# Transposing the normalised rows with the crossbar DMA instead of TensorE

## The chip, the cores and the metric

One core of a Trainium2 chip runs the kernel. The metric is the device time of one execution in microseconds (us), a median over runs; the lower the better. A core has TensorE (PE: matmuls and transposes, written to PSUM; PEld is its weight load), VectorE (DVE), ScalarE (ACT), GpSimd (POOL) and SyncE (SP, which here only issues DMAs). Each engine runs its own instructions in order, and they meet through semaphores.

## What is computed

128 graphs of 128 nodes with 256 features pass through two graph networks, each behind a layer norm and a ReLU, each with a residual. The first has three layers of masked attention and a feed-forward part, the second is one attention without a feed-forward part:

```python
for l in range(3):                                   # first network
    si, sj = x @ attn_w[l, :d], x @ attn_w[l, d:]
    scores = leaky(si[:, :, None] + sj[:, None, :] + attn_b[l])     # slope 0.2
    attn = softmax(where(mask, scores, -inf))
    h = layernorm(x + attn @ x, g1[l], beta1[l])
    ff = gelu(h @ W1[l] + b1[l]) @ W2[l] + b2[l]     # 256 -> 1024 -> 256
    x = layernorm(h + ff, g2[l], beta2[l])
...
out = x + elu(attention(relu(layernorm(x))))         # second network
```

## The kernel before, in words

Four graphs at a time make a group (GB = 4, T = 512 rows in all); there are 32 groups. A group passes three stages, one for each layer, so there are 96 stages; those of four groups are interleaved (stage k is layer (k % 12) // 4 of slot k % 4, twelve stages to an iteration). All engines run the same sequence of windows, one for each stage. Window k holds the feed-forward part of stage k, spread over eight steps, and around it what other stages need: the scores and softmax of stage k + 2, the aggregation, first norm and transposition of stage k + 1, the second norm of stage k - 1, and a third of the second network for an older group. Which third is the phase: in phase 1 its norm and score products, in phase 2 its scores and exponentials, in phase 0 its transposed probabilities and the product with hl, in two halves through one PSUM bank psT. In the first windows there is no second network yet.

Step m on the engines: TensorE computes hidden block m (`ffn1`, L428, six matmuls of 512 columns into psH) and adds hidden block m - 2 to the output (`ffn2`, L442, twelve matmuls of 256 columns into psY). ScalarE computes gelu m from psH twice (L565): as f16 into ghi, and as f32 back into psH. VectorE takes the difference of both, glo (L677). The last two blocks of `ffn2` are computed in the first two steps of the next window. So a matmul of `ffn2` in step m waits for glo m - 2, and a matmul of `ffn1` for glo m - 3, which frees one of three psH banks. "gelu m" and "glo m" below mean those of hidden block m.

Matrices are multiplied as two f16 parts, high and low. What is multiplied with W1 must have features on the partitions, so the normalised rows n (yb, f32, nodes on the partitions; the gains g1 are folded into W1) are turned:

- VectorE writes yb at step 3 (L775, semaphore n_ok), from the aggregation in the two PSUM banks psG.
- TensorE turns it at the end of step 4: eight f32 transposes of 128x128 (L513) into psG.
- ScalarE copies both banks at step 5, after gelu 5, to hth, the high part (L613).
- VectorE subtracts it from psG at step 5, after glo 5: htl, the low part (L817).
- `ffn1` of the next window reads hth and htl.

GpSimd computes the small columns of the norms and whole-tile operations of 1,024 columns: rb = yb * g1 + beta1 (L922, L925), xs = rr * g2 (L930), then + beta2 (L938), and sums for the output. The aggregation of stage k + 1 reads xs of stage k - 3. `junk` is a tile into which score products are written and which nobody reads. SyncE issues loads and stores at the start of its window, each behind the semaphore that frees its buffer.

## Time and profile before

| what | value |
|---|---|
| median of 3 runs | 2686.01 us (2685.63 to 2686.47) |
| the profiled execution | 2684.77 us, span 2683.0 us |
| TensorE clock over the span | 0.973 of full |
| TensorE busy | 2500.6 us, 93% |
| ScalarE, VectorE, GpSimd busy | 2036.4, 2039.7, 1620.9 us |
| the chain that ended last | TensorE 68%, VectorE 14%, ScalarE 12% |
| DMA queue of SyncE | 76.45 MB, 9.2% of 16 engines |

The span runs from the first to the last instruction; the profiled execution's own time is 1.8 us longer and lies 1.2 us below the median. In the rows, `out<-in` names the tiles written and read; a bracket at a row's end is the idle time of the engine before it and what ended it; `x4` says that equal instructions in a row are merged. Windows begin where the first `ffn1` matmul of a stage starts.

### The profile page before, as it was taken

Reading aid. Unit: us, or ns where it says so; the run is one execution under the profiler, and the core shown is the slowest. Engines: PE = TensorE matmul, PEld = TensorE weight load, DVE = VectorE, ACT = ScalarE, POOL = GpSimd, SP = SyncE. Lnnn points to the kernel's source line nnn. Section 1 sums busy time; section 2 is a strip of 40 time slices with the busy share of each in tenths; the row PEclk is TensorE's granted clock in tenths of the full one; section 3 lists DMA queues with packets and bytes.
Section 4 is the critical chain, followed back from the end, with each engine's and each line's share of the span. In section 5 each row is a group of like instructions: output and inputs, shape, how many; then the busy total and the mean of one; then the engine's idle time right before and its main releaser. Section 6 shows DMA issues by size and latency. Waiting matters only on the chain.

```text
span 2683.0 us, 52619 instructions
## 1 busy us (share of the span) xinstructions
PE 2500.6 (93%) x16775; PEld 1784.5 (67%) x16872; DVE 2039.7 (76%) x7288; ACT 2036.4 (76%) x4298; POOL 1620.9 (60%) x1617
## 2 busy tenths in 40 slices
PE   2899999999999999999999999999999999999962
PEld 2677766776667676766667766776766676776641
DVE  3777787778878787778877787877877788877753
ACT  2577778778787887778887888778887878878753
POOL 2355666557765676566765667555765657555662
PEclk7799999999999999999999999999999999999985
DMA  5100010001100020001100011000110001000000
GB/s 171 32 1 1 25 48 5 9 29 52 36 13 13 17 69 21 13 29 32 47 15 9 29 52 38 13 5 25 53 37 13 29 29 45 21 9 28 21 28 32
DMA packets 96571, 80.07 MB, mean 30 GB/s; under 512 B 8208, under 2 KB 94992, under 8 KB 96272
## 3 DMA queue, kind: packets, MB, share of 16 engines
q1 hardware_dynamic: 96272, 76.45, 9.2%
q8 instruction: 143, 2.34, 0.4%
q14 instruction: 156, 1.28, 0.2%
HBM read 59.66 MB, written 16.78 MB: 28 GB/s over the span
## 4 chain that ended last, share of the span: by engine, by line
PE 68%; DVE 14%; ACT 12%; issue 4%; POOL 1%; SPq 1%; DMA 0%; DVEq 0%; another core or an unknown queue 0%; POOLq 0%; ACTq 0%
PE psH L428 27%; PE psY L442 26%; PE psG L412 5%; DVE junk L661 3%; PE psG L513 2%; DVE glo L677 2%; ACT psH L565 2%; PE psT L406 2%; DVE st L649 2%; PE psT L498 2%; DVE yb L775 2%; ACT e L558 2%; PE psT L399 2%; ACT L565 2%; ACT le L558 2%
## 5 line engine op out<-in xcount | busy, mean ns | idle before, releaser
L442 PE MATMUL psY<-w2h,ghi 128*128 128x256 f16 x3072 | 837.7, 273 | 19.4 <-DVE glo L677 11.7
L565 ACT ACTIVATE ghi<-psH,b1col 128x512 f16<-128x512 f32 x768 | 532.9, 694 | 424.4 <-PE psH L428 423.2
L442 PE MATMUL psY<-w2l,ghi 128*128 128x256 f16 x3072 | 837.4, 273 | 0.0
L442 PE MATMUL psY<-w2h,glo 128*128 128x256 f16 x3072 | 837.3, 273 | 0.0
L677 DVE TENSOR_TENSOR glo<-psH,ghi 128x512 f16<-128x512 f32 x768 | 527.9, 688 | 369.1 <-ACT psH L565 368.7
L428 PE MATMUL psH<-hth,w1h 128*128 128x512 f16 x1536 | 582.6, 379 | 10.4 <-DVE glo L677 4.3
L428 PE MATMUL psH<-htl,w1h 128*128 128x512 f16 x1536 | 582.6, 379 | 0.0
L428 PE MATMUL psH<-hth,w1l 128*128 128x512 f16 x1536 | 582.6, 379 | 0.0
L565 ACT ACTIVATE psH<-psH,b1col 128x512 f32<-128x512 f32 x768 | 511.5, 666 | 0.0
L442 PEld LDWEIGHTS psY<-w2h,ghi 128*128 128x128 f16 x3072 | 300.5, 98 | 126.1 <-DVE glo L677 25.5
L442 PEld LDWEIGHTS psY<-w2l,ghi 128*128 128x128 f16 x3072 | 300.6, 98 | 101.7
L442 PEld LDWEIGHTS psY<-w2h,glo 128*128 128x128 f16 x3072 | 300.6, 98 | 34.8
L859 POOL TENSOR_SCALAR ln<-mv 128x4 f32<-128x4 f32 x160 | 38.3, 240 | 410.5 <-DVE mv L655 405.6
L428 PEld LDWEIGHTS psH<-hth,w1l 128*128 128x128 f16 x1536 | 150.4, 98 | 181.5 <-issue 0.6
L922 POOL TENSOR_TENSOR rb<-yb,rows 128x1024 f32<-128x1024 f32 x96 | 226.4, 2359 | 37.2 <-DVE yb L775 37.1
L925 POOL TENSOR_TENSOR rb<-rb,rows 128x1024 f32<-128x1024 f32 x96 | 226.1, 2355 | 7.5
L428 PEld LDWEIGHTS psH<-htl,w1h 128*128 128x128 f16 x1536 | 150.4, 98 | 109.5 <-issue 0.3
L428 PEld LDWEIGHTS psH<-hth,w1h 128*128 128x128 f16 x1536 | 150.3, 98 | 106.7 <-DVE glo L677 5.1
L544 ACT ACTIVATE rr<-rr,ln 128x256 f32<-128x256 f32 x384 | 199.4, 609 | 3.5 <-POOL ln L866 3.5
L889 POOL TENSOR_SCALAR kcol<-scol,abk 128x4 f32<-128x4 f32 x96 | 29.3, 305 | 284.8 <-DVE scol L661 284.5
L412 PE MATMUL psG<-xs,pts 128*128 128x256 f32 x768 | 184.1, 383 | 1.5
L861 POOL TENSOR_TENSOR ln<-ln,mhalf 128x4 f32<-128x4 f32 x160 | 177.2, 1108 | 13.3
(95 smaller groups left out, 4526.9 us busy)
## 6 DMA issues: line engine op xcount, KB each, us to landing
xin<-in_x_dram SPq DMA_DIRECT2D x32, 512.0 KB, 4.1
x<-in_x_dram SPq DMA_DIRECT2D x32, 512.0 KB, 5.4
out_dram<-ob SPq DMA_DIRECT2D x32, 512.0 KB, 3.3
adjin<-in_adj_dram SPq DMA_DIRECT2D x32, 256.0 KB, 4.2
adj<-in_adj_dram SPq DMA_DIRECT2D x32, 256.0 KB, 2.9
glo<-in_L_gnn_W_dram SPq DMA_DIRECT2D x3, 1024.0 KB, 4.9
ghi<-in_L_gnn_W_dram SPq DMA_DIRECT2D x3, 1024.0 KB, 5.3
rows<-in_L_gnn_g_dram SPq DMA_DIRECT2D x2, 384.0 KB, 5.1
```

The costliest lines, as they stand in the source:

```text
L399: pe.matmul(psT[:, b * P:(b + 1) * P], cols[:, b:b + 1].broadcast_to((P, P)), ident[:], start=(b == 0), stop=False, is_transpose=True, ski ...
L412: last = pe.matmul(psG[b // 2][:, b % 2 * D:(b % 2 + 1) * D], pt[:, b, :], vals[:, b, :], start=True, stop=True)
L428: last = pe.matmul(psH[hid(k, m)][:], w[:, l, c, m * P:(m + 1) * P], t[h][:, c, :], start=(n == 0), stop=(n == 3 * KD - 1))
L442: last = pe.matmul(psY[b // 2][:, b % 2 * D:(b % 2 + 1) * D], g[:, c, b * P:(b + 1) * P], w[:, l, c, :], start=(c == 0 and n == 0 and b % ...
L544: last = act.activation(dst[:, b, :], src[:, b, :], func, bias=ln[:, 3, b:b + 1], scale=ln[:, 1, b:b + 1])
L558: last = act.activation(e[:, b, :], v[:, b, :], ACT.Exp, bias=neg[:, b:b + 1], scale=-1.0, accum_out=sums[:, b:b + 1])
L565: last = act.activation(dst, psH[hid(k, m)][:], ACT.Gelu, bias=b1col[:, layer(k), m:m + 1], scale=1.0 / WSCALE)
L661: last = dve.tensor_tensor_reduce(junk[:, h * GB + b, :], src[:, b, :], ws[h], KINK if h else 1.0, 0.0, ALU.mult, ALU.add, cols[:, h * GB ...
L677: dve.tensor_tensor(glo[:, m, :], psH[hid(k, m)][:], ghi[:, m, :], ALU.subtract).then_inc(g_ok, 1)
L861: pool.tensor_tensor(ln[:, 1, :], ln[:, 0, :], mhalf[:], ALU.pow).then_inc(s, 1)
L922: pool.tensor_tensor(rb[h][:], yb[:], rows[:, l, 0:1, :].broadcast_to((P, GB, D)), ALU.mult).then_inc(rb_ok, 1)
L925: pool.tensor_tensor(rb[h][:], rb[h][:], rows[:, l, 1:2, :].broadcast_to((P, GB, D)), ALU.add).then_inc(rb_ok, 1)
```

## The change

n is no longer turned on TensorE. It is split into high and low part first, with nodes on the partitions, and each part is turned by a DMA that transposes 2-byte elements on its way through a crossbar.

- ScalarE, at step 3 after gelu 3, copies yb to nhl[0] as f16 (the high part, n_hi), and then copies yb in two halves into the PSUM banks psG (n_back), which VectorE has just finished reading.
- VectorE, at step 4 before glo 4, subtracts nhl[0] from psG into nhl[1] (n_lo).
- SyncE, at the end of its window, issues a transposing DMA from nhl[0] to hth behind n_hi, and one from nhl[1] to htl behind n_lo.
- TensorE waits for both landings (hth_in, htl_in) before the first matmul of the next window. So does VectorE, since `junk` now lies over nhl and its score products come first in a window.
- GpSimd adds beta2 for layers 0 and 1 one window later, after the small columns of the first norm.

The residual rb is computed from yb as before. The diff, without the declarations of semaphores:

```diff
@@ tiles @@
-        junk = sb("junk", [2 * GB, D], BF16)
+        nhl = sb("nhl", [2, KD, GB, P], F16)
+        junk = nhl[:].rearrange("p i c b d -> p (i c b d)").bitcast(BF16).rearrange("p (n d) -> p n d", d=D)
@@ SyncE @@
+            def turn_n(it, k):
+                for i, (dst, ready, landed) in enumerate(((hth, n_hi, hth_in), (htl, n_lo, htl_in))):
+                    sp.wait_ge(ready, stage(it, k, i + 1, i + 1))
+                    apart(sp)
+                    sp.dma_start_transpose(dst[k % 2][:].rearrange("p c (b i) -> p (c b) i", i=P),
+                                           nhl[:, i].rearrange("p c b d -> p (c b d)")).then_inc(landed, 16)
...
+                if has(it, k + 1):
+                    turn_n(it, k + 1)
@@ TensorE @@
                 if m == 0:
-                    pe.wait_ge(h_lo, stage(it, k, 2, 2))
+                    pe.wait_ge(hth_in, stage(it, k, 16, 16))
+                    pe.wait_ge(htl_in, stage(it, k, 16, 16))
...
-                    if step == 4 and has(it, k + 1):
-                        pe.wait_ge(n_ok, stage(it, k + 1, 1, 1))
-                        for c, ps in enumerate(psG):
-                            for b in range(GB):
-                                last = pe.transpose(ps[:, b * P:(b + 1) * P], yb[:, b, c * P:(c + 1) * P], ident[:])
-                            last.then_inc(nt_ps, 1)
@@ ScalarE @@
+                    if step == 3 and has(it, k + 1):
+                        act.wait_ge(n_ok, stage(it, k + 1, 1, 1))
+                        act.activation(nhl[:, 0].rearrange("p c b d -> p b c d"),
+                                       yb[:].rearrange("p b (c d) -> p b c d", d=P), ACT.Copy).then_inc(n_hi, 1)
+                        for pr, ps in enumerate(psG):
+                            act.activation(ps[:], flat(yb[:, 2 * pr:2 * pr + 2, :]), ACT.Copy).then_inc(n_back, 1)
...
-                    if step == 5 and has(it, k + 1):
-                        for c, ps in enumerate(psG):
-                            act.wait_ge(nt_ps, stage(it, k + 1, 2, c + 1))
-                            act.activation(hth[(k + 1) % 2][:, c, :], ps[:], ACT.Copy).then_inc(h_hi, 1)
@@ VectorE @@
+                if has(it, k):
+                    dve.wait_ge(hth_in, stage(it, k, 16, 16))
+                    dve.wait_ge(htl_in, stage(it, k, 16, 16))
                 for step in range(MF):
...
+                    if step == 4 and has(it, k + 1):
+                        dve.wait_ge(n_hi, stage(it, k + 1, 1, 1))
+                        for pr, ps in enumerate(psG):
+                            dve.wait_ge(n_back, stage(it, k + 1, 2, pr + 1))
+                            hi, lo = (nhl[:, i, :, 2 * pr:2 * pr + 2].rearrange("p c b d -> p b c d") for i in range(2))
+                            dve.tensor_tensor(lo, ps[:].rearrange("p (b c d) -> p b c d", c=KD, d=P), hi,
+                                              ALU.subtract).then_inc(n_lo, 1)
...
-                    if step == 5 and has(it, k + 1):
-                        for c, ps in enumerate(psG):
-                            dve.wait_ge(h_hi, stage(it, k + 1, 2, c + 1))
-                            dve.tensor_tensor(htl[(k + 1) % 2][:, c, :], ps[:], hth[(k + 1) % 2][:, c, :],
-                                              ALU.subtract).then_inc(h_lo, 1)
@@ GpSimd @@
+                if has(it, k - 2) and layer(k - 2) < L - 1:
+                    s = (k - 2) % SLOTS
+                    pool.wait_ge(x_ok, stage(it, k - 2, 2, 1))
+                    pool.tensor_tensor(xs[s][:], xs[s][:], rows[:, layer(k - 2), 3:4, :].broadcast_to((P, GB, D)),
+                                       ALU.add).then_inc(x_ok, 1)
...
-                    else:
-                        pool.tensor_tensor(xs[s][:], xs[s][:], rows[:, l, 3:4, :].broadcast_to((P, GB, D)),
-                                           ALU.add).then_inc(x_ok, 1)
```

On ScalarE, in the middle of a phase 2 window, the order before is:

```order
L565 ACTIVATE ghi<-psH,b1col 128x512 [waits ffn1_ps]
L565 ACTIVATE psH<-psH,b1col 128x512
L565 ACTIVATE ghi<-psH,b1col 128x512 [waits ffn1_ps]
L565 ACTIVATE psH<-psH,b1col 128x512
L544 ACTIVATE rr<-rr,ln 128x256 [waits ln2_small]
L544 ACTIVATE rr<-rr,ln 128x256 x3
L565 ACTIVATE ghi<-psH,b1col 128x512 [waits ffn1_ps]
L565 ACTIVATE psH<-psH,b1col 128x512
L613 ACTIVATE hth<-psG 128x512 [waits nt_ps] x2
L565 ACTIVATE ghi<-psH,b1col 128x512 [waits ffn1_ps]
L565 ACTIVATE psH<-psH,b1col 128x512
```

The ghi rows are gelu 3, 4, 5 and 6. The same place in the changed kernel (L573 is gelu, L552 the normalisation of rr):

```order
L573 ACTIVATE ghi<-psH,b1col 128x512 [waits ffn1_ps]
L573 ACTIVATE psH<-psH,b1col 128x512
L617 ACTIVATE nhl<-yb 128x4x2x128 [waits n_ok]
L620 ACTIVATE psG<-yb 128x512 x2
L573 ACTIVATE ghi<-psH,b1col 128x512 [waits ffn1_ps]
L573 ACTIVATE psH<-psH,b1col 128x512
L552 ACTIVATE rr<-rr,ln 128x256 [waits ln2_small]
L552 ACTIVATE rr<-rr,ln 128x256 x3
L573 ACTIVATE ghi<-psH,b1col 128x512 [waits ffn1_ps]
L573 ACTIVATE psH<-psH,b1col 128x512
```

Two copies have left the place between gelu 5 and gelu 6, and three have come in between gelu 3 and gelu 4.

On VectorE, from yb (step 3) to the end of a window without the second network, before:

```order
L775 TENSOR_SCALAR yb<-psG,mv,ln 128x256 [waits ln1_small,rb_ok]
L775 TENSOR_SCALAR yb<-psG,mv,ln 128x256 x3
L677 TENSOR_TENSOR glo<-psH,ghi 128x512 [waits gelu_ok] x3
L817 TENSOR_TENSOR htl<-psG,hth 128x512 [waits h_hi] x2
L677 TENSOR_TENSOR glo<-psH,ghi 128x512 [waits gelu_ok]
```

and in the changed kernel, to the first row of the next window, where L687 is glo, L828 is the scaled identity added to the probabilities, and L671 is a score product into junk, which is shown under the name nhl:

```order
L788 TENSOR_SCALAR yb<-psG,mv,ln 128x256 x3
L687 TENSOR_TENSOR glo<-psH,ghi 128x512 [waits gelu_ok]
L796 TENSOR_TENSOR nhl<-psG,nhl 128x2x2x128 [waits n_back,n_hi]
L796 TENSOR_TENSOR nhl<-psG,nhl 128x2x2x128 [waits n_back]
L687 TENSOR_TENSOR glo<-psH,ghi 128x512 [waits gelu_ok] x3
L828 SCALAR_TENSOR_TENSOR pts<-ident,rsum,psT 128x128 [waits agg_ps,pt_ps,probs]
L828 SCALAR_TENSOR_TENSOR pts<-ident,rsum,psT 128x128 x3
L687 TENSOR_TENSOR glo<-psH,ghi 128x512 [waits gelu_ok]
L671 ISA nhl,scol<-rr,rows 128x256 [waits n2_ok,score_cols,htl_in,hth_in]
```

The two subtractions stand between glo 3 and glo 4 and no longer after glo 5, and the first score product of a window waits for the landings.

## Rows read from the trace of the kernel before

The columns of the timeline are start, duration, engine, line, operation, tiles and shapes. After the length of a stretch, rows 2 have the busy times (and counts) of PE, PEld, DVE, ACT and POOL, then TensorE's clock, the DMA share and GB/s.

**Rows 1.** the page's busy line: busy us (share) x instructions

```profile
PE 2500.6 (93%) x16775; PEld 1784.5 (67%) x16872; DVE 2039.7 (76%) x7288; ACT 2036.4 (76%) x4298; POOL 1620.9 (60%) x1617
```

**Rows 2.** busy us by stretch: plain, phase 1, 2, 0

```profile
214.65:239.18 24.53, 24.48 (x171) 17.48 (x170) 17.75 (x61) 17.93 (x36) 13.33 (x14) 1.00 0.01 1
1386.64:1412.28 25.64, 24.84 (x170) 17.33 (x169) 20.77 (x79) 20.86 (x41) 15.79 (x16) 1.00 0.04 12
1412.28:1438.05 25.77, 25.30 (x175) 17.98 (x174) 18.16 (x68) 20.45 (x48) 15.46 (x15) 1.00 0.07 22
1438.05:1464.75 26.70, 26.65 (x183) 19.39 (x181) 21.38 (x76) 19.90 (x41) 14.59 (x17) 1.00 0.00 1
```

**Rows 3.** timeline of ScalarE, phase 2, gelu 4 to gelu 6

```profile
1430.22 0.69 ACT L565 ACTIVATE ghi<-psH,b1col 128x512 f16<-128x512 f32 x1
...
1434.46 1.10 ACT L613 ACTIVATE hth<-psG 128x512 f16<-128x512 f32 x2
1435.42 0.72 ACT L565 ACTIVATE ghi<-psH,b1col 128x512 f16<-128x512 f32 x1
```

**Rows 4.** timeline, phase 2: glo 5 and its first reader

```profile
1434.59 0.69 DVE L677 TENSOR_TENSOR glo<-psH,ghi 128x512 f16<-128x512 f32 x1 [2.41 <-ACT psH L565]
...
1436.74 0.27 PE L442 MATMUL psY<-w2h,ghi 128*128 128x256 f16 x1
```

**Rows 5.** timeline, a plain window: transposes, glo 5, its reader

```profile
230.05 1.04 PE L513 MATMUL psG<-ident,yb 128*128 128x128 f32 x8
230.93 0.38 PE L428 MATMUL psH<-hth,w1h 128*128 128x512 f16 x1
...
234.78 0.69 DVE L677 TENSOR_TENSOR glo<-psH,ghi 128x512 f16<-128x512 f32 x1 [2.41 <-ACT psH L565]
...
237.87 0.27 PE L442 MATMUL psY<-w2h,ghi 128*128 128x256 f16 x1
```

**Rows 6.** timeline, phase 1: glo 5 and its first reader

```profile
1407.78 0.69 DVE L677 TENSOR_TENSOR glo<-psH,ghi 128x512 f16<-128x512 f32 x1 [2.41 <-ACT psH L565]
...
1410.97 0.27 PE L442 MATMUL psY<-w2h,ghi 128*128 128x256 f16 x1
```

**Rows 7.** timeline, phase 0: ob copies, next user of psT

```profile
1454.24 0.84 ACT L620 ACTIVATE ob<-psT,lrinv 128x256 f32<-128x256 f32 x2
...
1456.93 0.38 PE L498 MATMUL psT<-hl,lpts 128*128 128x256 f32 x1
```

**Rows 8.** timeline, phase 2: glo 3, TensorE waiting for it

```profile
1430.34 0.69 DVE L677 TENSOR_TENSOR glo<-psH,ghi 128x512 f16<-128x512 f32 x1 [2.74 <-ACT psH L565]
...
1431.09 0.28 PE L442 MATMUL psY<-w2h,ghi 128*128 128x256 f16 x1 [0.42 <-DVE glo L677]
```

**Rows 9.** groups by shape: busy us, mean ns | idle us before

```profile
L513 PE MATMUL psG<-ident,yb 128*128 128x128 f32 x768 | 102.0, 276 | 26.5 <-DVE yb L775 26.5
...
L606 ACT ACTIVATE ea<-ea 128x1024 f32<-128x1024 f32 x32 | 33.3, 1042 | 0.0
...
L538 ACT ACTIVATE ghi<-ghi 128x2048 f32<-128x2048 f32 x3 | 5.7, 1905 | 26.0 <-DMA ghi<-in_L_gnn_W_dram 26.0
```

**Rows 10.** timeline: start of the first window; hl after loads

```profile
88.40 1.97 PE L513 MATMUL psG<-ident,yb 128*128 128x128 f32 x8 [4.16 <-DVE yb L775]
...
92.01 0.58 PE L428 MATMUL psH<-hth,w1h 128*128 128x512 f16 x1 [0.79 <-DVE htl L817]
...
1308.85 0.60 ACT L544 ACTIVATE hl<-x,ln 128x256 f32<-128x256 f32 x1 [0.48 <-POOL ln L866]
```

**Rows 11.** DMA issues (KB each, us to landing); SyncE's timeline

```profile
adjin<-in_adj_dram SPq DMA_DIRECT2D x32, 256.0 KB, 4.2
adj<-in_adj_dram SPq DMA_DIRECT2D x32, 256.0 KB, 2.9
...
b1raw<-in_L_gnn_b_dram SPq DMA_DIRECT2D x3, 4.0 KB, 6.3
...
2.39 5.67 SPq L323 DMA_DIRECT2D b1raw<-in_L_gnn_b_dram  x3
```

More of the change, by code:

```diff
@@ L246, in graph_networks_kernel @@
         n_ok = sem("n_ok")
-        nt_ps = sem("nt_ps")
-        h_hi = sem("h_hi")
-        h_lo = sem("h_lo")
+        n_hi = sem("n_hi")
+        n_lo = sem("n_lo")
+        n_back = sem("n_back")
+        hth_in = sem("hth_in")
+        htl_in = sem("htl_in")
         rb_ok = sem("rb_ok")
@@ L931, in window @@
                                        rows[:, l, 2:3, :].broadcast_to((P, GB, D)), ALU.mult).then_inc(x_ok, 1)
-                    pool.wait_ge(x_ok, stage(it, k - 1, 2, 1))
                     if l == L - 1:
+                        pool.wait_ge(x_ok, stage(it, k - 1, 2, 1))
                         g = (k - 1) // PER * SLOTS + s
```

## The prediction

> **What bounds the kernel now.** I read the page first. TensorE is busy for 93% of the span, and no other engine reaches 77% [rows 1]. So one would expect work taken off TensorE to come off the time. Then I cut the span at the first hidden-layer matmul of each window (a window is one pass of the code, 96 in all; eight steps each), because stages with different limits hide in an average. The four kinds of window [rows 2] are: without the second network, called plain here, 24.53 us (11 of them); with it, 25.64 (phase 1), 25.77 (phase 2) and 26.70 us (phase 0), 28 of each; one more is the last. In a plain one, 24.48 of 24.53 us are TensorE's. In phases 1 and 2 it idles 0.80 and 0.47 us.
>
> Next the groups of instructions with the idle time before them, and last the timelines, to see how far TensorE is from waiting where it does not wait. In a phase 2 window ScalarE runs gelu 3, gelu 4, the four rr normalisations, gelu 5, the two hth copies and gelu 6 with no gap [rows 3]. ScalarE, idle 24% of the span, has no idle time in just the stretch into which the change puts more. The glo of step 5 ends at 1434.59 + 0.69 = 1435.28, and the matmul that needs it starts at 1436.74 [rows 4]: slack 1.46 us. I call this number the slack of a window, and read the smallest after step 3 in each kind:
> - plain: 234.78 + 0.69 = 235.47, needed at 237.87: 2.40 us [rows 5]
> - phase 1: 1407.78 + 0.69 = 1408.47, needed at 1410.97: 2.50 [rows 6]
> - phase 2: 1.46 [rows 4]
> - phase 0: not a glo but the ob copy, which frees psT for the second half of the attention product: 1454.24 + 0.84 = 1455.08, needed at 1456.93: 1.85 [rows 7]. Of the four phase 0 windows of an iteration, read the same way, two others have 1.63 and 1.82, and one is bound by glo 5 with 1.48.
>
> Even when TensorE does wait for a glo, it starts 0.06 us after its end (1430.34 + 0.69 to 1431.09, [rows 8]); so a slack can be eaten down to 0.06.
>
> **TensorE: eight transposes go.** As rows they last 276 ns each [rows 9], but they are pipelined: in a plain window the eight start at 230.05 and the next matmul at 230.93 [rows 5], so 0.88 us a window, and with the wait for yb (26.5 us in all [rows 9], nearly all of it in phase 1) that is 96 x 0.88 + 26.5 = 111 us. This is what the change could give if TensorE alone set the time.
>
> **ScalarE: the price.** Removed at step 5: two hth copies, 1434.46 to 1435.42, so 0.96 us [rows 3]. Added, but at step 3, ahead of gelu 4: one copy of 1,024 columns SBUF to SBUF and two of 512 columns SBUF to PSUM. No row has these forms. Nearest is the 1,024-column exponential, 1042 ns [rows 9]. Consecutive copies overlap by about 0.13 us (the two hth run 1.10 us but the next starts after 0.96), so 0.91. For the copies to PSUM I take the pitch of the hth copies, 0.48 each. Sum I = 0.91 + 0.95 = 1.86 us, delaying gelu 4, the normalisations and gelu 5. Bounds: columns alone cost (1905 - 1042) / 1024 = 0.84 ns [rows 9], so 2,048 columns at least 1.73; with no overlap at all 1.04 + 1.10 = 2.14. I take 1.86 as it comes from copies without bias. From gelu 6 on only 1.86 - 0.96 = 0.9 is left, where slack is 4 us.
>
> **Each window's sum** is the later of two: TensorE earlier by what it lost, or the delayed release, I + 0.06 - slack.
> - plain: 1.86 + 0.06 - 2.40 = -0.48, x11 = -5.3
> - phase 1: -0.58 (the 0.88 and the yb wait are both gained, then mostly given back), x28 = -16.2
> - phase 2: +0.46, x28 = +12.9. Here TensorE already waits for glo 3, which the removal doesn't move, so it gains nothing even before gelu 4.
> - phase 0: +0.29, +0.07, +0.10, +0.44, mean 0.22, x28 = +6.3
>
> Together -2.3 us. These shifts add over windows, as ScalarE waits for TensorE again at gelu 7 and 0.
>
> **VectorE.** Two subtractions of 128x512 out of PSUM go and two of the same size come, earlier; glo has this form too and takes 0.69 us [rows 4]. They wait for the copies back, and glo 4 queues behind them; but the last ends about 0.75 us after the last copy, while gelu 4, two instructions on, ends 1.2 us after it. So they cost nothing; without that cover they would hold glo 4 up by what they last, at most 1.4 us a window. Behind the new wait at the window's start are the eight score products and glo 0.
>
> **GpSimd: beta2 later.** L938 leaves the end of a window and is run after the next window's ln1, where GpSimd otherwise waits for statistics; its reader, the aggregation, comes two windows later. I cost it at nothing. In one window of an iteration, the one after the loads, hl already waits for GpSimd [rows 10]; there the rr product follows the normalisation, delayed by 1.86, and the lateness passes through hl, kink and the exponentials. I estimate 0.7 us there, x7 = +5; that is a reading of the chain, bounds 0 and 1.4.
>
> **SyncE and the crossbar.** The two transposing DMAs, 256 KB each, are issued at the end of SyncE's window code, behind loads and a store in the same queue; those were released early in the window, microseconds ahead. A load behind a transpose waits for n_lo, mid-window, and had its own release later than that. No transpose is in the trace of before. What they must meet: in phase 2, gelu 4 stood at 1430.22 [rows 3]; copies end 2.00 later, low part ready at +2.72 = 1432.94; the next window starts at 1438.05 + 0.46 = 1438.51. So 5.6 us from low part ready to landed; phase 1 and the plain windows give 5.6 too (67 windows), phase 0 7.9. Nearest rows: 256 KB lands in 2.9 us by one row and in 4.2 by another, and 4 KB cut into 1,024 pieces in 6.3 [rows 11]. I take 4.2, the slower of the two of this size, so hidden with 1.4 us to spare; at 6.3 it costs 0.7 x 67 = 47 us. Below nothing it can't be, since nothing waits for more than a landing.
>
> The first window has no cover: yb is ready just before 88.40 and TensorE starts at 92.01 [rows 10], 3.7 us; now 1.86 + 0.14 + 0.7 + 4.2 = 6.9, so +3.2.
>
> The Trainium skill, in DMA: Bandwidth & Descriptors, Latency and other measured facts, gives 261 GB/s for a transposing DMA, by which 256 KB takes an estimated 1.0 us beyond the fixed part; by that the forecast stands. In VectorE: DVE Perf Modes, The three transpose paths, it gives 1309 ns for one 128x128 block on the crossbar; if eight blocks went one after another, one DMA would be an estimated 10.5 us, the two 21, and the change would cost over a millisecond. No run here shows either yet.
>
> **Sum against the profiled execution:** 2684.8 - 2.3 + 5 + 3.2 = 2690.7. The median of the runs is 1.2 us above it, so 2692 us, about 0.2% slower. I take 0.2%, 5.4 us, as what can be told from no change.
>
> **Rivals.**
> 1. The copies are cheaper than I say: faster. Its place is ScalarE between gelu 3 and 4; its price 94 us for each us of I (95 windows). It decides from I = 1.74 down; at the bound 1.73 the time is 2692 - 12 = 2680. For it: no row shows a copy into PSUM, so its fixed part is free to be small. If slack was misread as well by 0.2 us, 2661. Against: the bound has no fixed cost at all. Chance 0.18.
> 2. The crossbar lands late: TensorE and VectorE stand at each window's start, behind hth_in and htl_in. For it: pieces cost (6.3 us for 4 KB), the two DMAs share a queue, and transposing writes 2-byte elements. Price: 6.3 gives 2692 + 47 = 2739; each further us adds 67 to 95. Chance 0.28.
> 3. The crossbar goes block by block: eight blocks at 1.9 us (three DMAs of 1,024 pieces held SyncE for 5.67 us, 1.9 each [rows 11]) are 15 us a DMA and 30 for two. A window is then 17.9 us up to the copies (1412.28 to 1430.22), 0.9 for the first of them and 30: 49 us, and 96 of them 4700 us. For it only the piece row. Chance 0.05. The Trainium skill's 1309 ns a block would lead the same way, to an estimated 40 us a window.
> 4. TensorE alone counts: 2686 - 111 = 2575. Against it the gap-free ScalarE rows. Chance 0.01.
> The forecast itself (I from 1.74 to 2.14, landing hidden) has 0.48, and its own range is 2680 to 2718.
>
> **Range.** From 2670 (rival 1 with a little misreading) to 2765 (landing at 6.7 us); outside, about 0.07 below and 0.12 above. Faster by over 0.2% is below 2680.6: 0.19. Within, 2680.6 to 2691.4: 0.26, the lower half of the forecast's own range. Slower: 0.55.
>
> **What the profile after would show.** ScalarE: nhl<-yb near 1.04 us and psG<-yb near 0.62, then gelu 4 directly, 1.9 us later than now. TensorE: new waits psY <- glo at steps 5 to 7 in phase 2, and psT <- ob in phase 0; none for DMA at a window's start. Plain windows 24.05 us, phase 1 25.06, phase 2 26.2, phase 0 26.9. The DMA list: landing of hth and htl under 5.6 us. Waits of psH for a DMA would make it rival 2; plain windows of 23.9 us would speak for rival 1, of 23.7 for rival 4.

## The result and the profile after: 39 us slower, with TensorE waiting for the last gelus

The changed kernel takes 2725.19 us (median of 4 runs, 2722.31 to 2725.67) where the kernel before takes 2685.82 beside it: a ratio of 1.0144, 95% interval 1.0132 to 1.0157. Forecast were 2692, with a range of 2670 to 2765. So the direction and the range hold, and the middle of the forecast is 33 us short. The profiled execution took 2722.31 us, its span is 2719.8. Line numbers have moved: in the changed kernel ffn1 is L442, ffn2 L456, gelu L573, glo L687, the normalisation of rr and of hl L552, the first copy L617, the copies back L620, ob L630.

The page's busy line and the chain of waits of the changed kernel (to be read beside [rows 1]):

```profile
PE 2441.9 (90%) x16007; PEld 1687.8 (62%) x16104; DVE 2045.7 (75%) x7288; ACT 2133.2 (78%) x4394; POOL 1619.6 (60%) x1617
PE 46%; ACT 34%; DVE 9%; issue 7%; POOL 1%; SPq 1%; DMA 1%; another core or an unknown queue 0%; ACTq 0%; DVEq 0%; POOLq 0%
```

TensorE's busy time is 59 us less, with 768 rows fewer (the 96 x 8 transposes), and the span is 37 us more. The four windows of [rows 2] again, in the same order (columns: the stretch, its us, then busy us of TensorE, its weight loads, VectorE, ScalarE and GpSimd; granted clock, DMA share, GB/s):

```profile
217.78:241.96 24.18, 23.84 (x162) 16.47 (x161) 17.71 (x62) 18.87 (x38) 13.01 (x13) 1.00 0.12 22
1405.65:1430.78 25.13, 24.02 (x163) 16.40 (x162) 20.09 (x76) 21.59 (x42) 15.71 (x14) 1.00 0.22 32
1430.78:1457.19 26.41, 24.70 (x167) 16.90 (x166) 18.48 (x70) 21.46 (x50) 15.31 (x14) 1.00 0.17 41
1457.19:1484.39 27.20, 26.00 (x174) 18.44 (x173) 21.64 (x77) 21.23 (x43) 14.74 (x17) 1.00 0.11 21
```

Every kind moved the way that was forecast: plain 24.53 to 24.18 (forecast 24.05), phase 1 25.64 to 25.13 (25.06), phase 2 25.77 to 26.41 (26.2), phase 0 26.70 to 27.20 (26.9). Each is a little above its forecast. ScalarE in the phase 2 window, gelu 3 to gelu 5 (beside [rows 3]):

```profile
1447.61 0.69 ACT L573 ACTIVATE ghi<-psH,b1col 128x512 f16<-128x512 f32 x1
1448.20 0.65 ACT L573 ACTIVATE psH<-psH,b1col 128x512 f32<-128x512 f32 x1
1448.77 1.05 ACT L617 ACTIVATE nhl<-yb 128x1024 f16<-128x1024 f32 x1
1449.72 1.12 ACT L620 ACTIVATE psG<-yb 128x512 f32<-128x512 f32 x2
1450.76 0.68 ACT L573 ACTIVATE ghi<-psH,b1col 128x512 f16<-128x512 f32 x1
...
1451.90 2.07 ACT L552 ACTIVATE rr<-rr,ln 128x256 f32<-128x256 f32 x4
1453.86 0.68 ACT L573 ACTIVATE ghi<-psH,b1col 128x512 f16<-128x512 f32 x1
```

The copies start at 1448.77 and gelu 4 at 1450.76: the insertion is 1.99 us, forecast 1.86. What TensorE waits for (columns: us in total, times, longest us):

```profile
PE psY L456 <- DVE glo L687: 79.7, 124, 1.3
PE psT L512 <- ACT ob L630: 35.9, 31, 2.0
...
PE psY L456 <- DVE rr L697: 13.1, 8, 3.4
PE psH L442 <- issue: 10.6, 4, 2.8
...
PE psT L419 <- ACT ob L630: 6.6, 6, 1.2
PE psH L442 <- DMA htl<-nhl: 5.3, 1, 5.3
```

Before, the first two were 11.7 us in 28 waits and 8.2 us in 4. The only wait of a hidden-layer matmul (L442) for a DMA is the one of the first window. The two transposing DMAs, 256 KB each, land in 3.1 us:

```profile
hth<-nhl SPq DMA_TRANSPOSE x96, 3.1
htl<-nhl SPq DMA_TRANSPOSE x96, 3.1
```

### The profile page after: what moved, and what is told of

It reads as the page before. It is cut to its first block, busy times and chain, and to the rows that moved or that the text cites. A ratio compares the mean times of both kernels' runs of the same rounds, so it can differ in the third digit from the quotient of the medians.

```text
span 2719.8 us, 51937 instructions
## 1 busy us (share of the span) xinstructions
PE 2441.9 (90%) x16007; PEld 1687.8 (62%) x16104; DVE 2045.7 (75%) x7288; ACT 2133.2 (78%) x4394; POOL 1619.6 (60%) x1617
## 2 busy tenths in 40 slices
DMA packets 299323, 130.37 MB, mean 48 GB/s; under 512 B 210960, under 2 KB 297744, under 8 KB 299024
## 4 chain that ended last, share of the span: by engine, by line
PE 46%; ACT 34%; DVE 9%; issue 7%; POOL 1%; SPq 1%; DMA 1%; another core or an unknown queue 0%; ACTq 0%; DVEq 0%; POOLq 0%
PE psH L442 17%; PE psY L456 17%; PE psG L425 5%; ACT e L566 5%; ACT psH L573 5%; ACT L573 4%; ACT L566 4%; ACT ghi L573 4%; ACT psG L620 4%; DVE glo L687 2%; DVE nhl L671 2%; ACT nhl L617 2%; PE psT L419 2%; PE psT L412 2%; ACT le L566 2%
## 5 line engine op out<-in xcount | busy, mean ns | idle before, releaser
L456 PE MATMUL psY<-w2h,ghi 128*128 128x256 f16 x3072 | 839.4, 273 | 92.8 <-DVE glo L687 79.7
L456 PE MATMUL psY<-w2h,glo 128*128 128x256 f16 x3072 | 837.4, 273 | 0.0
L456 PE MATMUL psY<-w2l,ghi 128*128 128x256 f16 x3072 | 837.4, 273 | 0.0
L687 DVE TENSOR_TENSOR glo<-psH,ghi 128x512 f16<-128x512 f32 x768 | 528.4, 688 | 383.8 <-ACT psH L573 383.4
L573 ACT ACTIVATE ghi<-psH,b1col 128x512 f16<-128x512 f32 x768 | 530.1, 690 | 335.6 <-PE psH L442 326.6
L442 PE MATMUL psH<-hth,w1h 128*128 128x512 f16 x1536 | 583.6, 380 | 19.3 <-issue 10.6
L442 PE MATMUL psH<-htl,w1h 128*128 128x512 f16 x1536 | 583.7, 380 | 0.0
L442 PE MATMUL psH<-hth,w1l 128*128 128x512 f16 x1536 | 583.7, 380 | 0.0
L573 ACT ACTIVATE psH<-psH,b1col 128x512 f32<-128x512 f32 x768 | 509.6, 664 | 0.0
L456 PEld LDWEIGHTS psY<-w2h,ghi 128*128 128x128 f16 x3072 | 300.1, 98 | 244.5 <-DVE glo L687 143.3
L456 PEld LDWEIGHTS psY<-w2l,ghi 128*128 128x128 f16 x3072 | 300.7, 98 | 87.8
L456 PEld LDWEIGHTS psY<-w2h,glo 128*128 128x128 f16 x3072 | 300.6, 98 | 34.9
L442 PEld LDWEIGHTS psH<-hth,w1l 128*128 128x128 f16 x1536 | 150.6, 98 | 182.2 <-issue 1.7
L945 POOL TENSOR_TENSOR rb<-rb,rows 128x1024 f32<-128x1024 f32 x96 | 225.7, 2351 | 7.5
L442 PEld LDWEIGHTS psH<-hth,w1h 128*128 128x128 f16 x1536 | 150.5, 98 | 117.0 <-issue 18.1
L442 PEld LDWEIGHTS psH<-htl,w1h 128*128 128x128 f16 x1536 | 150.5, 98 | 109.8 <-issue 0.8
L950 POOL TENSOR_TENSOR xs<-rr,rows 128x1024 f32<-128x1024 f32 x64 | 150.6, 2354 | 99.5 <-ACT rr L552 99.5
L552 ACT ACTIVATE rr<-rr,ln 128x256 f32<-128x256 f32 x384 | 199.2, 606 | 3.5 <-POOL ln L881 3.5
L796 DVE TENSOR_TENSOR nhl<-psG,nhl 128x512 f16<-128x512 f32 x192 | 123.7, 686 | 81.5 <-ACT psG L620 81.5
```

The lines of the kernel that those rows point to most:

```text
L442: last = pe.matmul(psH[hid(k, m)][:], w[:, l, c, m * P:(m + 1) * P], t[h][:, c, :], start=(n == 0), stop=(n == 3 * KD - 1))
L456: last = pe.matmul(psY[b // 2][:, b % 2 * D:(b % 2 + 1) * D], g[:, c, b * P:(b + 1) * P], w[:, l, c, :], start=(c == 0 and n == 0 and b % ...
L552: last = act.activation(dst[:, b, :], src[:, b, :], func, bias=ln[:, 3, b:b + 1], scale=ln[:, 1, b:b + 1])
L573: last = act.activation(dst, psH[hid(k, m)][:], ACT.Gelu, bias=b1col[:, layer(k), m:m + 1], scale=1.0 / WSCALE)
L687: dve.tensor_tensor(glo[:, m, :], psH[hid(k, m)][:], ghi[:, m, :], ALU.subtract).then_inc(g_ok, 1)
L796: dve.tensor_tensor(lo, ps[:].rearrange("p (b c d) -> p b c d", c=KD, d=P), hi, ALU.subtract).then_inc(n_lo, 1)
```

## Experiments

Gains and losses by window are differences between two traces, from one window's first hidden-layer matmul to the next's. Windows are numbered 0 to 11 within an iteration. Windows 2, 5, 8, 11 are phase 1; 3, 6, 9, 0 phase 2; 1, 4, 7, 10 phase 0. Means are over six of the eight iterations, the second to the seventh.

### What leaves TensorE, and what comes to ScalarE, each alone

e2 takes the eight transposes out of the kernel before and nothing else:

```diff
-                    if step == 4 and has(it, k + 1):
-                        pe.wait_ge(n_ok, stage(it, k + 1, 1, 1))
-                        for c, ps in enumerate(psG):
-                            for b in range(GB):
-                                last = pe.transpose(ps[:, b * P:(b + 1) * P], yb[:, b, c * P:(c + 1) * P], ident[:])
-                            last.then_inc(nt_ps, 1)
...
-                            act.wait_ge(nt_ps, stage(it, k + 1, 2, c + 1))
+                            act.wait_ge(n_ok, stage(it, k + 1, 1, 1))
```

> The kernel before without TensorE's eight transposes a window (left out: n isn't turned, the copies to hth and htl read the untransposed bank and wait for yb). This prices what leaves TensorE. Theory: with gelu 4 to gelu 5 not delayed, the slack of 1.46 us and more covers the 0.88, so all windows gain it, and phase 1 its wait too: minus 84 to minus 111, 2575 to 2602. Rival (ScalarE's gap-free stretch sets the window in phases 1 and 2 even so): only plain and some phase 0 windows gain, minus 10 to minus 35, 2650 to 2676.

Measured: 2636.51 us, ratio 0.9816 (0.980 to 0.9833), 50 us less. Plain windows get 0.87 us shorter, phase 0 0.87, phase 1 1.1, and phase 2 nothing: 25.77 before and 25.77 now. The reason stands in e2's trace. In its phase 2 window TensorE has finished the hidden-layer products of step 5 earlier, and then stands at glo 3, which has not moved:

```profile
1401.70 0.38 PE L428 MATMUL psH<-hth,w1l 128*128 128x512 f16 x1
1403.37 0.28 PE L442 MATMUL psY<-w2h,ghi 128*128 128x256 f16 x1 [1.29 <-DVE glo L671]
```

Before, the same wait was 0.42 us [rows 8]; 0.87 more is just what the transposes had filled. In phase 1, too, TensorE now waits for glo 3, for 0.7 us, so that of the transposes and the wait for yb (0.9 us) together only 1.1 us are gained. So both theories of this run missed: all windows gain but those of phase 2. The prediction had said this of phase 2 (it "gains nothing even before gelu 4"); the expectation for this run forgot it. Taking the transposes off TensorE is worth 50 us by itself, not 111.

e1 puts three copies of yb on ScalarE into the kernel before, between gelu 3 and gelu 4 (all to a spare tile in SBUF, none to PSUM):

```diff
+                    if step == 3 and has(it, k + 1):
+                        act.wait_ge(n_ok, stage(it, k + 1, 1, 1))
+                        act.activation(spare[:, 0], yb[:], ACT.Copy)
+                        for pr in range(2):
+                            act.activation(flat(spare[:, 1, 2 * pr:2 * pr + 2, :]), flat(yb[:, 2 * pr:2 * pr + 2, :]), ACT.Copy)
```

> The kernel before, with nothing added but three copies of yb on ScalarE between gelu 3 and gelu 4 (one of 1,024 columns, two of 512), written to a spare buffer that nobody reads; transposes on TensorE and everything else stay. Theory (lateness of ScalarE is the whole loss): the insertion lasts 1.8 to 2.0 us; plain and phase 1 windows don't move (slack 2.4 and 2.5), phase 2 grows by 0.4 to 0.6, phase 0 by 0.2 to 0.4, the last phase 0 of an iteration by more: 20 to 40 us in all, 2706 to 2726. Rival (the loss of the change lies in the crossbar, in beta2 or in the wait of VectorE at a window's start): under 5 us.

Measured: 2776.33 us, ratio 1.0334 (1.0317 to 1.0351): 90 us, over twice the upper end of what was expected. Its insertion is 1.99 us too. Phase 2 grows by 1.29 us, phase 0 by 1.02, plain and phase 1 windows by 0.3. The excess lies at the windows' ends: in e1 the two hth copies still stand behind gelu 5, so gelu 6 and 7 and the htl subtractions are late by the whole insertion, and pts, which stands behind these on VectorE, with them. In e1's plain window pts ends at 219.43 and TensorE's aggregation from it starts at 219.49, so that the second step starts 4.62 us after the first where it was 4.33. So the change is cheaper than its insertion by a second thing besides the transposes: it takes 0.96 us off ScalarE before gelu 6. Added up, e1 and e2 give +90 - 50 = +40, and the change is +39. That is near, but it is a sum of different windows (phase 2: 1.29 + 0.06 there, 0.63 in the change), so the agreement is partly luck.

### beta2 alone

e3 moves the beta2 addition as the change does, and nothing else.

> The kernel before with beta2 alone added late. Theory: within 0.1% of before, 2683 to 2689. Rival (the windows around an iteration's start, 13 us longer than forecast, are GpSimd's order): 7 to 13 us slower.

Measured: 2685.94 us, ratio 1.0001 (0.9991 to 1.0011). No window moves by more than 0.04 us in the mean. It costs nothing, and the rival falls.

### The price of the insertion

e11 leaves out one of the copies back, e12 both, and nothing else changes:

```diff
-                        for pr, ps in enumerate(psG):
-                            act.activation(ps[:], flat(yb[:, 2 * pr:2 * pr + 2, :]), ACT.Copy).then_inc(n_back, 1)
+                        act.activation(psG[0][:], flat(yb[:, 0:2, :]), ACT.Copy).then_inc(n_back, 2)
```

> The changed kernel with one of the two copies back left out (the second bank isn't refilled, so half of the low part comes from stale data). The insertion between gelu 3 and gelu 4 falls from 1.99 to 1.45 us and nothing else changes. Theory (delay minus slack, window by window): plain -0.5 us against the changed kernel, phase 1 -0.5, phase 2 -0.55, phase 0 -0.5: about 51 us less, 2668 to 2682, so 94 us for each us of insertion. Rival (the ends of the windows, the loop and GpSimd carry the loss): under 20 us less, above 2705.

> As e11 with both copies back left out (the low part comes from stale data; VectorE still reads PSUM, GpSimd is left where it is). Insertion 0.91 us. Theory: the delay is now below every slack, so TensorE's own time decides: plain -0.88 against before, phase 1 -1.1, phase 0 -0.87, phase 2 at before's length because of glo 3, as without transposes: 2636 to 2648. Rival (94 us for each us of insertion without end): 2620 to 2628. It also prices what e4 and e9 lost by reading yb from SBUF.

Measured: 2677.40 us for e11, ratio 0.9965 (0.9951 to 0.9979), as expected, and 2648.82 for e12, ratio 0.9861 (0.9844 to 0.9877), 0.8 us above what was expected; both rivals fall. The insertion is 1.46 us in e11 and 0.94 in e12. The first 0.53 us give back 48 us, or 90 us for each us, against 94 forecast; the next 0.52 us only 29. That is the bend that a slack makes: with 0.94 us left, the delay is under the slacks, and the windows of e12 are near those without transposes (this view's columns as above, the same four windows):

```profile
214.82:238.48 23.66, 23.61 (x163) 16.61 (x161) 17.66 (x62) 17.83 (x35) 13.02 (x13) 1.00 0.12 23
1370.11:1394.64 24.53, 23.77 (x162) 16.52 (x161) 20.43 (x77) 20.77 (x40) 15.65 (x14) 1.00 0.21 33
1394.64:1420.42 25.78, 24.43 (x168) 17.05 (x166) 18.56 (x69) 20.43 (x47) 15.32 (x14) 1.00 0.17 42
1420.42:1446.44 26.02, 25.97 (x175) 18.43 (x173) 21.25 (x75) 19.98 (x40) 14.75 (x17) 1.00 0.12 22
```

Plain 23.66 is TensorE's own time, phase 2 25.78 is glo 3's. The two copies back, 1.04 us a window, cost the changed kernel 2725 - 2649 = 76 us. With the landing of both transposes in the way, e12 still gains 38 us on before: the crossbar is not what makes the change slow. (What they leave out is that psG is filled again: half of the low part in e11, and all of it in e12, comes from stale data.)

### The crossbar itself

e8 replaces the transposing DMAs by plain ones of the same bytes.

```diff
-                    sp.dma_start_transpose(dst[k % 2][:].rearrange("p c (b i) -> p (c b) i", i=P),
-                                           nhl[:, i].rearrange("p c b d -> p (c b d)")).then_inc(landed, 16)
+                    sp.dma_start(dst[k % 2][:].rearrange("p c n -> p (c n)"),
+                                 nhl[:, i].rearrange("p c b d -> p (c b d)")).then_inc(landed, 16)
```

> The changed kernel with the two transposing DMAs a window made plain copies of the same 256 KB, same queue, same waits (left out: n isn't turned). Theory: the landing is hidden in all windows but the first, so within 0.2% of the changed kernel, 2720 to 2728; only the start is up to 2 us shorter. Rival (299,323 packets instead of 96,571 disturb something beyond their landing, such as the loads or the fetch of instructions at the loop's end): faster by 6 us or more.

Measured: 2722.25 us, ratio 1.0136 (1.0121 to 1.0152), and the packets fall from 299,323 to 124,219. The intervals of this run and of the changed kernel overlap. A plain DMA lands in 2.3 us, a transposing one in 3.1. By kinds of window the two traces agree within 0.02 us, save around the start of an iteration; the first window starts 1.0 us earlier. (Window 0 grows by 0.66 us here and by 0.93 in the changed kernel: there the granted clock fell after two turns of the loop, here after one; see the last section.) The rival falls.

### The low part from yb in SBUF: why the copies back are there

e4 leaves the copies back out and lets VectorE subtract from yb itself, which computes the same:

```diff
-                            dve.tensor_tensor(lo, ps[:].rearrange("p (b c d) -> p b c d", c=KD, d=P), hi,
+                            dve.tensor_tensor(lo, yb[:, 2 * pr:2 * pr + 2, :].rearrange("p b (c d) -> p b c d", d=P), hi,
                                               ALU.subtract).then_inc(n_lo, 1)
```

> The changed kernel without the two copies of yb back into PSUM: VectorE takes the low part from yb in SBUF (same values). The insertion falls from 1.99 to about 0.91 us. Theory: plain windows 0.88 us under before, phase 1 1.5, phase 2 0.5, phase 0 0.7, and the extra in the last windows of an iteration goes: 2600 to 2615, ratio 0.968 to 0.974 to before. Rival 1 (VectorE reading two SBUF operands while GpSimd works on yb takes twice the 0.7 us a subtraction, or holds GpSimd up): glo 4 is late instead, 2640 to 2680. Rival 2 (the crossbar or the added waits are the loss): stays within 1% of the changed kernel, above 2700.

Measured: 2842.42 us, ratio 1.059 (1.0571 to 1.0608), 194 us above e12, which differs only in the operand. The mechanism of rival 1 holds, but the time lies 162 us above its range of 2640 to 2680. e4's group of subtractions (busy us, mean ns), and one pair of them beside GpSimd's rb products:

```profile
L792 DVE TENSOR_TENSOR nhl<-yb,nhl 128x512 f16<-128x512 f32 x192 | 354.6, 1885 | 27.7 <-ACT nhl L616 27.7
```

```profile
1461.63 2.36 POOL L938 TENSOR_TENSOR rb<-yb,rows 128x1024 f32<-128x1024 f32 x1
...
1463.35 3.95 DVE L792 TENSOR_TENSOR nhl<-yb,nhl 128x512 f16<-128x512 f32 x2 [0.28 <-ACT nhl L616]
1464.07 2.68 POOL L941 TENSOR_TENSOR rb<-rb,rows 128x1024 f32<-128x1024 f32 x1
```

With the bank as their operand the subtractions take 686 ns in the changed kernel; here 1885 in the mean, from 676 to 2849, and the second rb grows from 2351 to 2580 ns. The pair of 3.95 us holds up glo 4, which starts at 1467.22. The Trainium skill, in SBUF — State Buffer, Who interferes with whom, says that a VectorE instruction with two SBUF inputs and a GpSimd instruction that reads SBUF exclude each other for a whole instruction; this pair of rows agrees.

e9 adds one wait: GpSimd's rb comes after the low part.

```diff
-                    pool.wait_ge(n_ok, stage(it, k + 1, 1, 1))
+                    pool.wait_ge(n_lo, stage(it, k + 1, 2, 2))
```

> As e4 (low part from yb in SBUF, no copies back), but GpSimd's rb product now waits for the low part, so that it doesn't read SBUF while VectorE's two subtractions do. In e4 these took 678 to 2834 ns, as they stood beside a rb of 2,355 ns. Theory (they waited for GpSimd): they last 0.7 us each again, the insertion on ScalarE is 0.91, TensorE keeps what it gained in plain, phase 1 and phase 0 windows, and phase 2 stays at before's length as TensorE waits for glo 3 there: 2636 to 2652, as with no transposes at all. Rival 1 (two SBUF operands cost 1.9 us by themselves): as e4, above 2800. Rival 2 (rb 2.4 us later makes GpSimd the late one, in the residual and in ob): 2665 to 2720.

Measured: 2718.72 us, ratio 1.0119 (1.0103 to 1.0134). The subtractions take 0.69 us again:

```profile
L792 DVE TENSOR_TENSOR nhl<-yb,nhl 128x512 f16<-128x512 f32 x192 | 124.2, 688 | 27.7 <-ACT nhl L616 27.7
```

Rival 1 falls and it was the overlap; but the time lies in the range of rival 2, 2665 to 2720. Plain windows and phase 1 gain in full (23.66 and 24.53 us), while the windows in which GpSimd also adds residuals lose: window 10 grows by 1.96 us, window 11 by 4.44, and there TensorE waits for VectorE's rr:

```profile
1646.50 2.07 ACT L551 ACTIVATE hl<-x,ln 128x256 f32<-128x256 f32 x4 [3.36 <-POOL ln L877]
...
1649.32 2.60 POOL L921 TENSOR_TENSOR x<-x,rows 128x1024 f32<-128x1024 f32 x1
1649.64 2.56 DVE L668 CUSTOM_DVE_ANT_0 nhl<-hl,uu 128x256 bf16<-128x256 f32 x1
1651.88 2.53 POOL L926 TENSOR_TENSOR ob<-ob,x 128x1024 f32<-128x1024 f32 x1
1652.13 1.28 DVE L694 SCALAR_TENSOR_TENSOR rr<-psY,rb 128x512 f32<-128x512 f32 x2
...
1653.54 0.39 PE L455 MATMUL psY<-w2h,ghi 128*128 128x256 f16 x1 [4.09 <-DVE rr L694]
```

This is not a wait for rb: in all of e9 VectorE stands idle before rr for 1.8 us. rr stands in VectorE's order behind the score products of hl. These start late, as hl waited 3.36 us (0.39 in the changed kernel) for a small column of GpSimd, which works without a pause of over 0.2 us from the rb products, released at 1632.00 by the low part, to this column; and the fourth of them, with both operands in SBUF, takes 2.56 us instead of 0.42 beside GpSimd's x product. So the overlap that e9 takes off the subtractions comes back at the score products. In windows 1 and 10 some of them are stretched in the same way (by 2.8 us an iteration in each), and in windows 3, 4, 6, 7 and 9 by 0.7 us each; in the kernel before none is.

### The last phase 0 window of an iteration, and a mixed version

In the changed kernel this window (window 10) grows by 1.66 us, the other phase 0 windows by 0.40. Its VectorE and ScalarE at step 5 and TensorE at step 7:

```profile
1637.49 1.37 DVE L659 BATCH_NORM_STATS2 st<-xin 128x6 f32<-128x256 f32 x4
1639.01 0.38 DVE L665 BATCH_NORM_AGGREGATE mv<-st 128x2 f32<-128x6 f32 x4 [0.15 <-DVE st L659]
1639.31 0.84 DVE L819 TENSOR_SCALAR ea<-psT,lrinv 128x256 f32<-128x256 f32 x2
1640.07 0.68 DVE L687 TENSOR_TENSOR glo<-psH,ghi 128x512 f16<-128x512 f32 x1
1640.18 0.84 ACT L630 ACTIVATE ob<-psT,lrinv 128x256 f32<-128x256 f32 x2 [2.40 <-DVE ea L819]
...
1641.17 0.63 PE L419 MATMUL psT<-ident,e 128*128 128x128 f32 x4 [1.16 <-ACT ob L630]
```

Only here both statistics (of x1 and of xin) stand between glo 4 and ea; glo 4 is 1.99 us late, so ea, ob and the transposes of e, which need ob's bank, are late too. In the trace of before the slack at this place can be read as well; it is smaller than any that the prediction reads, 1619.21 - (1617.60 + 0.84) = 0.77 us:

```profile
1617.60 0.84 ACT L620 ACTIVATE ob<-psT,lrinv 128x256 f32<-128x256 f32 x2 [1.08 <-DVE ea L799]
...
1619.21 0.60 PE L406 MATMUL psT<-ident,e 128*128 128x128 f32 x4
```

e5 moves the block with ea ahead of the statistics:

> The changed kernel with one block of VectorE's code moved: in phase 0 the product ea (half 2) now stands ahead of the statistics of x1 and xin in step 5, not behind them. Theory for the last phase 0 window of an iteration (1.3 us longer than forecast: ob's second half, and with it the transposes of e, come behind both statistics): those seven windows lose about 1.3 us each, 2713 to 2720. Rival (their excess is that of any late glo, or of GpSimd): no change, 2722 to 2728.

Measured: 2728.20 us, ratio 1.0158 (1.0144 to 1.0171), not faster. Window 10 did what was expected, it grows by 0.57 us instead of 1.66, and the last hidden-layer matmul is 2.7 us earlier (2618.82 against 2621.52). That is less than the 6.5 us that window 10 gives back in all, as windows 11 and 0 take 2.9 us of it. But behind it, in the last windows, which have only the second network, the end comes 9.3 us later: there ea waits for TensorE's attention product, and the statistics of x1, on which the next group hangs, now wait behind it. From e5's trace:

```profile
2690.04 0.88 DVE L808 TENSOR_SCALAR ea<-psT,lrinv 128x256 f32<-128x256 f32 x2 [3.10 <-PE psT L512]
2690.83 1.40 DVE L659 BATCH_NORM_STATS2 st<-x 128x6 f32<-128x256 f32 x4
```

So the reading of window 10 is shown, and the edit is no gain.

e10 is e9 with this order as well:

> e9 and the order of e5 together. Theory: the last phase 0 window of an iteration gains up to 0.6 us more, so 0 to 5 us under e9. Rival: equal to e9 or slower, as glo 5 comes behind ea.

Measured: 2737.36 us, ratio 1.0191 (1.0176 to 1.0207), 19 us above e9. Window 10 gains 0.8 us, window 11 loses 2.2 more, and the last windows lose as in e5. The rival holds.

e13 puts together what helped where it helped. Besides what is shown here, it has ea ahead of the statistics in all windows with a hidden layer:

```diff
+    def straight(k):
+        return k % PER in range(1, 9)
...
+                        if straight(k):
+                            act.sem_inc(n_back, 2)
+                        else:
+                            for pr, ps in enumerate(psG):
+                                act.activation(ps[:], flat(yb[:, 2 * pr:2 * pr + 2, :]), ACT.Copy).then_inc(n_back, 1)
...
+                            src = flat(yb[:, 2 * pr:2 * pr + 2, :]) if straight(k) else ps[:]
...
+                    if straight(k):
+                        pool.wait_ge(n_lo, stage(it, k + 1, 2, 2))
```

> A version that computes everything: in the eight windows 1 to 8 of an iteration the low part comes from yb in SBUF and rb waits for it (e9), in the four where GpSimd also adds the residual it comes from PSUM (the changed kernel), and ea stands ahead of the statistics except in the last windows that have no hidden layer. Theory by windows of e9 and e5: about -0.4 us an iteration, -7 in the first, +4 at the start: 2675 to 2690, equal to before. Rival (GpSimd's lateness carries over into window 9 and on): 2690 to 2715.

Measured: 2676.53 us, ratio 0.9961 (0.9947 to 0.9976): 10 us faster than the kernel before and 49 faster than the changed one, near the low end of what was expected. Its gain is in windows 1 to 8; windows 9 to 11 and 0 cost together 3.5 us an iteration. How much each of its three parts gives was not run apart.

### Mean change of each window against the kernel before

The second to the seventh iteration; us. In the first row the windows' numbers, then the kernels.

```text
window               0      1      2      3      4      5      6      7      8      9     10     11
changed kernel     0.93   0.36  -0.49   0.64   0.49  -0.51   0.63   0.36  -0.51   0.64   1.66   1.02
e1 insertion       1.12   1.01   0.56   1.27   1.02   0.26   1.33   1.03   0.24   1.29   2.04   1.15
e2 no transposes   0.14  -0.87  -0.88  -0.00  -0.87  -1.11   0.11  -0.87  -1.11   0.07  -0.60  -0.29
e12 no copy back   0.08  -0.68  -1.10   0.00  -0.68  -1.10   0.00  -0.55  -1.10   0.00   0.36   0.26
e9 rb after low    0.95   0.94  -1.10   0.63  -0.68  -1.10   0.33  -0.54  -1.10   0.36   1.96   4.44
e13 mixed          0.85  -0.68  -1.09   0.39  -0.55  -1.11   0.39  -0.68  -1.10   1.01   0.58   1.04
```

## Why the prediction was right in direction and 33 us short

When the last window starts the changed kernel is 35.3 us behind (4.6 at the first window, 30.8 in the 95 between); the sum was -2.3 + 5 + 3.2 = 5.9. Term by term:

- **What bounds the kernel: right.** ScalarE's gap-free stretch and the slack of each kind of window decide. The new waits are where they were forecast: psY for glo, psT for ob, none for DMA at a window's start but the first. Plain and phase 1 windows became shorter, phases 2 and 0 longer.
- **TensorE's part: the waits right, the full price not.** "This is what the change could give if TensorE alone set the time", 111 us, was a bound for a rival only. e2 shows that TensorE's own edit is worth 50: glo 3 takes all of it in phase 2, as the prediction says, and 0.7 us of it in each phase 1 window, which it doesn't say.
- **I = 1.86 us: mis-sized by 0.13.** The copies as rows were right for the first (1055 ns, forecast 1.04 us) and near for the others (598 ns each, 0.62); but the first delays the next by 0.95 us (1449.72 - 1448.77), where 0.91 was taken, and the two copies back by 1.04 (1450.76 - 1449.72), where 0.95 was, the pitch of the hth copies. At 94 us for each us of I this is 12 us. With 1.99 the formula gives plain 1.99 + 0.06 - 2.40 = -0.35 and phase 1 -0.45 (measured -0.35 and -0.50), phase 2 +0.59 (0.63), phase 0 +0.35 in the mean (0.40). The bounds, 1.73 to 2.14, held it. e11 measures the price at 90 us for each us.
- **Phase 0: one window of four missed.** "Of the four phase 0 windows of an iteration, read the same way, two others have 1.63 and 1.82, and one is bound by glo 5": the windows were read for the next user of psT in the attention product only. Window 10's ob also holds the bank that step 7's transposes of e need, behind two statistics, with a slack of 0.77 us in the trace of before. That is 9.2 us in seven windows where 1.6 were forecast, so 7.7 us. e5 shows it: with the order changed the window grows by 0.57.
- **The window after the loads, +5: too small by 9.** The forecast saw the chain (rr product, normalisation, hl) in one window, and estimated 0.7 us. Where no loop turn falls between, window 11 has that: it grows by 0.3 in two of three cases, where the kind's forecast was -0.5. But in window 0 the same lateness of GpSimd passes once more, through the statistics of xin and the normalisation of xs, and these grow by 1.4 to 1.5 us in place of 0.6. The seven pairs of windows 11 and 0 are 12.8 us longer in all, forecast 4.1. At the four turns of the loop TensorE's pause is also longer (last section), by 4.4 us in all, and behind two of them step 0 takes 1.4 and 1.5 us more at the lower clock; how much of the 12.8 us is the turn's is left open, since the pause lets GpSimd catch up.
- **beta2 at nothing: right.** e3: 1.0001.
- **Copies, subtractions and glo 4: right.** The second subtraction ends at 1450.42 + 1.29 = 1451.71 and glo 4 starts at 1452.02, for gelu 4.
- **Landing: right that it is hidden, mis-sized in its value.** 4.2 us were taken and 3.1 measured, against 5.6 available. Rival 2 (late crossbar), given 0.28, falls by e8, and rival 3 with it: eight blocks went in one DMA of 3.1 us. The 1309 ns a block of the Trainium skill (VectorE: DVE Perf Modes, The three transpose paths) is thus no price per block of a larger DMA here; its 261 GB/s (DMA: Bandwidth & Descriptors, Latency and other measured facts), an estimated 1.0 us beyond the fixed part, fits into the 3.1.
- **The start, +3.2: 2.7 of its own kind, 4.6 in all.** From yb ready to the first matmul there were 3.7 us and are now 96.57 - 90.19 = 6.4. The other 1.85 us lie in the loads ahead of yb, where the kernels of the experiments differ by up to as much (the first window of e1 starts 2.5 us later than before's, of e2 1.4, of e3 0.2, with the same loads).

In sum: 7.7 us from window 10, 8.6 from windows 11 and 0 (12.8 against 4.1), 1.4 from the start, and 11.8 from the 74 other windows, of which I gives 0.13 x 74 = 9.6: 29.5, and with the 5.9 forecast 35.4, against 35.3 measured. The last 2.2 us have no term of their own; over 1 of them lies in window 10 of the first iteration, which was counted as plain. (The medians lie 39.4 us apart, the spans 36.8: the last window and what follows it are 1.5 us longer, and the changed kernel's profiled execution is 2.9 us under its median.) Of the range's upper part, up to 2765, most had been meant for the crossbar; it held for another reason.

## What to carry to other kernels

Work moved off the busiest engine is worth what the next release leaves of it: take the work out alone and see which windows shrink, before asking what its new place costs. Insert work on another engine only up to the slack of what follows it, and read that slack for every later user of every buffer, in every kind of window, the rare ones and the last ones too. Where a copy into PSUM looks idle, look whether it keeps VectorE off SBUF while GpSimd reads there; and order GpSimd behind it only in the windows in which GpSimd has time, after a look at what its later work then stands beside.

## What the runs showed of the hardware

- **Two SBUF operands beside GpSimd.** The same subtraction of 128x512 takes 686 ns with one operand in PSUM and 1885 in the mean with both in SBUF while rb runs (e4); 688 when rb waits (e9). A score product of two SBUF operands goes from 0.42 to 2.56 us beside GpSimd's x product (e9). ScalarE's copies of yb don't slow down beside the same rb product (1055 ns in the changed kernel, 1056 in e1, and 1055 in e9, where rb comes after them).
- **Pause at the turn of the loop.** Of the seven starts of an iteration four are turns of a loop, and there TensorE pauses between its last psY and its first psH matmul. Before it is 1.35 to 1.83 us, in the changed kernel 2.45 to 2.83 us, of which the profile shows no releaser. The same place at one turn before, and in the changed kernel:

```profile
1648.62 0.39 PE L428 MATMUL psH<-hth,w1h 128*128 128x512 f16 x1 [1.43 <-DVE glo L677]
```

```profile
1672.23 0.60 PE L442 MATMUL psH<-hth,w1h 128*128 128x512 f16 x1 [2.78 <-issue]
```

The pause goes with how late TensorE's last wait of the iteration was released, read as the time from the end of glo 5 to its first reader: 2.4 us (before) or 1.46 (e2) go with pauses of 1.35 to 1.86 us, 0.51 (e12) with 2.20 to 2.55, 0.06 (changed kernel) with 2.45 to 2.83. VectorE's pause at the turn is 2.3 to 2.6 us before and 2.3 to 2.5 after. A reading that fits: the turn costs each engine some 2.5 us, and TensorE hides a part of it when its last instructions were released early. No run changed the loop, so this is argued, not shown. After two of the four pauses of the changed kernel, of 2.45 and 2.78 us, the granted clock fell from 2.4 GHz to 1.2 for a while: its mean is 0.76 and 0.78 over the 6.4 us behind them, and the first hidden-layer matmuls come 0.40 to 0.43 us apart instead of 0.22. After the other two, of 2.49 and 2.83 us, they come at 0.22 us, so the pause's length alone doesn't tell; before, with pauses of up to 1.83 us, the mean stayed at 1.00 after all four. Step 0 of the two slower windows took 6.35 and 6.51 us instead of 4.98.
